# Bringing 1/std of each token to all partitions as a row through DRAM, in place of a transposition on TensorE

## The diff under test

The copy of the transposed x (xTs) is kept as it is, with the std of each token in a 129th column in place of ones. The 1/std goes onto the exponentials instead (ekT, four scaled ScalarE activations in place of one copy). For xh, SyncE stores rstd to DRAM as a row of 512 values, loads that row to all 128 partitions, and GpSimd multiplies x, as it was loaded, by it. The transposition back, its copy and GpSimd's xhT are gone. x is loaded two chunks ahead in place of four.

```diff
+    row_s = nc.dram_tensor("row_scratch", (2, CH), F32).ap()
...
 # SyncE
-                    if S.has(-4):
-                        sp.wait_ge(xT_ps, S.upto(0))
-                        load_a1(*of(b, s + 4))
+                    if S.has(1):
+                        row = row_s[S.slot(1, 2)]
+                        sp.wait_ge(x_rstd, S.upto(1))
+                        settle(sp)
+                        if S.has(3):
+                            sp.wait_ge(xh_sb, S.upto(3))
+                            settle(sp)
+                        sp.dma_start(row.rearrange("(t p) -> p t", p=C), rstd[:, S.slot(1, 4), :], allow_slow_non_contiguous=True).then_inc(
+                            row_st[S.slot(1, 2)], 16)
+                    if S.has(-2):
+                        if S.has(2):
+                            sp.wait_ge(xh_sb, S.upto(2))
+                            settle(sp)
+                        load_a1(*of(b, s + 2))
                     if S.has(A2 - 4):
                         ...
                         load_q(of(b, s - A2 + 4)[1])
+                    if S.has(1):
+                        sp.wait_ge(row_st[S.slot(1, 2)], 16 * S.in_slot(1, 2))
+                        settle(sp)
+                        sp.dma_start(rows[:, S.slot(1, 2), :], row.partition_broadcast(C)).then_inc(row_in[S.slot(1, 2)], 16)
                     if S.has(A2 + 1):
                         sp.wait_ge(x1_sb, S.upto(A2 + 1))
                         store_x1(halves[s >= D + 1], *of(b, s - A2 - 1))
...
 # TensorE
                 if S.has(4):
                     pe.wait_ge(g_res, S.upto(4))
+                    pe.wait_ge(x_std, S.upto(4))
                     pe.wait_ge(ekT_sb, S.upto(4))
                     for t in range(TL):
-                        i = pe.matmul(G, ekT[...], xhT[:, S.slot(4, 4), t, :], ...)
+                        i = pe.matmul(G, ekT[...], xTs[:, S.slot(4, 4), t, :], ...)
...
-                if S.has(1):
-                    pe.wait_ge(ln, S.upto(1))
-                    if S.has(3):
-                        pe.wait_ge(ekT_sb, S.upto(3))
-                    for t in range(TL):
-                        i = pe.transpose(kx_b[:, tile(t)], xhT[:, S.slot(1, 4), t, 0:C], ident[:])
-                    i.then_inc(xh_ps, 1)
...
 # ScalarE
-                if S.has(2):
-                    act.wait_ge(xh_ps, S.upto(2))
-                    if S.has(4):
-                        act.wait_ge(q_ps, S.upto(4))
-                    act.copy(xh[:, S.slot(2, 2), :], kx_b[:]).then_inc(xh_sb, 1)
...
-                    act.copy(ekT[:, S.slot(3, 2), :], kx_b[:]).then_inc(ekT_sb, 1)
+                    act.wait_ge(x_rstd, S.upto(3))
+                    for t in range(TL):
+                        i = act.activation(ekT[:, S.slot(3, 2), t * C:(t + 1) * C], ekT_b[:, t * C:(t + 1) * C], ACT.Copy,
+                                           scale=rstd[:, S.slot(3, 4), t:t + 1])
+                    i.then_inc(ekT_sb, 1)
...
 # GpSimd; the first lines stand at the head of its step
                     pool.tensor_tensor(srstd[:, p, :], veps[:, 2, :], minus_half[:], ALU.pow).then_inc(s_rstd, 1)
+                if S.has(2):
+                    pool.wait_ge(x_in[S.slot(2, 4)], 16 * S.in_slot(2, 4))
+                    if S.has(4):
+                        pool.wait_ge(q_ps, S.upto(4))
+                    pool.wait_ge(row_in[S.slot(2, 2)], 16 * S.in_slot(2, 2))
+                    pool.tensor_tensor(xh[:, S.slot(2, 2), :], xin[:, S.slot(2, 4), :], rows[:, S.slot(2, 2), :], ALU.mult).then_inc(xh_sb, 1)
                 if S.has(4):
                     pool.wait_ge(q_rec, S.upto(4))
...
-                if S.has(1):
-                    ...
-                    pool.tensor_tensor(xhT[:, S.slot(1, 4), :, 0:C], xTs[:, p, :].rearrange("n (t c) -> n t c", c=C),
-                                       rstd[:, p, :].unsqueeze(2).to_broadcast([C, TL, C]), ALU.mult).then_inc(ln, 1)
...
 # VectorE, ahead of the scaling of G
+                if S.has(1):
+                    dve.wait_ge(x_rstd, S.upto(1))
+                    if S.has(5):
+                        dve.wait_ge(g_ps, S.upto(5))
+                    dve.reciprocal(xTs[:, S.slot(1, 4), :, C], rstd[:, S.slot(1, 4), :]).then_inc(x_std, 1)
```

More of the change, by code:

```diff
@@ L108, in build @@
         x_in = [sem(f"x_in{i}") for i in range(4)]
[L109 to L112, removed]
+        xT_ps, x_bn, xT_sb, x_mv, x_var, x_rstd, x_std = (
+            sem(s) for s in ("xT_ps", "x_bn", "xT_sb", "x_mv", "x_var", "x_rstd", "x_std"))
+        row_st = [sem(f"row_st{i}") for i in range(2)]
+        row_in = [sem(f"row_in{i}") for i in range(2)]
+        xh_sb, k_ps, kc_max, k_max, al_sb, ek_sb, ekT_ps, ekT_sb, g_res, g_ps = (
+            sem(s) for s in ("xh_sb", "k_ps", "kc_max", "k_max", "al_sb", "ek_sb", "ekT_ps", "ekT_sb", "g_res", "g_ps"))
         q_ps, q_max, q_sub, q_exp, q_tot, q_rec, q_nrm, qh_ps, qh_sb = (
@@ L175, in build @@
         mv = sa("mv", [C, 2, TL, 2])
-        rstd = sa("rstd", [C, 2, TL])
+        rstd = sa("rstd", [C, 4, TL])
+        rows = sa("rows", [C, 2, CH])
         w_mean = sa("w_mean", [C, 3])
-        xTs = sa("xTs", [C, 2, CH])
-        xhT = sa("xhT", [C, 4, TL, C + 1])
+        xTs = sa("xTs", [C, 4, TL, C + 1])
         xh = sa("xh", [C, 2, CH])
@@ L212, in build @@
         xT_b, k_b, q_b, o_b, x1T_b = bank[1], bank[2], bank[3], bank[4], bank[5]
-        kx_b, oq_b = bank[6], bank[7]
+        ekT_b, oq_b = bank[6], bank[7]
         o_t, x1T_t = [o_b, k_b], [x1T_b, q_b]
@@ L602, in image @@
                         load_x2(*of(b, s - A2 + 3))
-            for i in range(4):
+            for i in range(2):
                 load_a1(0, i)
@@ L674, in step @@
                     pe.wait_ge(g_res, S.upto(4))
+                    pe.wait_ge(x_std, S.upto(4))
                     pe.wait_ge(ekT_sb, S.upto(4))
                     for t in range(TL):
-                        i = pe.matmul(G, ekT[:, S.slot(4, 2), tile(t)], xhT[:, S.slot(4, 4), t, :], start=False, stop=False,
+                        i = pe.matmul(G, ekT[:, S.slot(4, 2), tile(t)], xTs[:, S.slot(4, 4), t, :], start=False, stop=False,
                                       skip_group_check=True)
@@ L681, in step @@
                     pe.wait_ge(ek_sb, S.upto(3))
-                    if S.has(2):
-                        pe.wait_ge(xh_sb, S.upto(2))
+                    if S.has(4):
+                        pe.wait_ge(ekT_sb, S.upto(4))
                     for t in range(TL):
-                        i = pe.transpose(kx_b[:, tile(t)], ek[:, S.slot(3, 2), tile(t)], ident[:])
+                        i = pe.transpose(ekT_b[:, tile(t)], ek[:, S.slot(3, 2), tile(t)], ident[:])
                     i.then_inc(ekT_ps, 1)
@@ L704, in step @@
                     pe.wait_ge(q_nrm, S.upto(4))
+                    if S.has(5):
+                        pe.wait_ge(qh_sb, S.upto(5))
                     if S.has(A2 + 1):
@@ L835, in step @@
                     act.wait_ge(x_bn, S.upto(0))
-                    if S.has(2):
-                        act.wait_ge(ln, S.upto(2))
-                    act.copy(xTs[:, S.slot(0, 2), :], xT_b[:]).then_inc(xT_sb, 1)
+                    if S.has(4):
+                        act.wait_ge(g_ps, S.upto(4))
+                    act.copy(xTs[:, S.slot(0, 4), :, 0:C], xT_b[:].rearrange("n (t c) -> n t c", c=C)).then_inc(xT_sb, 1)
                 if S.has(3):
@@ L960, in step @@
                     pool.tensor_scalar(veps[:, 0, :], mv[:, p, :, 1], 1e-6, None, ALU.add).then_inc(x_var, 1)
-                    if S.has(2):
-                        pool.wait_ge(ln, S.upto(2))
+                    if S.has(4):
+                        pool.wait_ge(ekT_sb, S.upto(4))
                     pool.wait_ge(x_var, S.upto(0))
-                    pool.tensor_tensor(rstd[:, p, :], veps[:, 0, :], minus_half[:], ALU.pow).then_inc(x_rstd, 1)
+                    pool.tensor_tensor(rstd[:, S.slot(0, 4), :], veps[:, 0, :], minus_half[:], ALU.pow).then_inc(x_rstd, 1)
             def tail(S):
@@ L1014, in _ @@
             chain(dve.memset(thT[:, :, :, C:C + 1], 1.0))
-            for i in range(4):
-                chain(dve.memset(xhT[:, i, :, C:C + 1], 1.0))
             dve.wait_ge(w_in, 8 * 16)
```

## The computation

```python
h = (x - mean_c(x)) / sqrt(var_c(x) + 1e-6)         # layer norm over the channels of a token
q, k, v = split(einsum('bcxy,oc->boxy', h, w_qkv))  # 4 heads of 32
q = softmax(q over a head's 32 channels) * 32**-0.5
k = softmax(k over all tokens of the image)
context = k @ (v / n)^T;  out = w_out @ (context^T @ q) + b_out
x = x + layernorm_c(out) * g
t = tokens(x)                                       # then a recurrent layer on the tokens:
y_t = sigmoid(batchnorm(W @ layernorm(t))_t + V @ y_(t-1));  return t + y
```

## Baseline

| what | value |
|---|---|
| time, median of 3 runs (lowest to highest) | 4873.88 us (4871.43 to 4877.39) |
| the profiled execution's own time | 4873.73 us |
| its span | 4871.9 us |
| busy over the span: PE, VectorE (DVE), ScalarE (ACT), GpSimd (POOL) | 96%, 87%, 80%, 78% |
| busy from 1,500 to 2,500 us: PE, DVE, ACT, POOL | 989.51, 914.97, 849.13, 818.31 us |
| most instructions that run once a step, from 1,500 to 2,500 us | 139 or 140 times |
| DMA engines' mean busy share and bytes moved there | 53%, 147 GB/s |
| to landing (median): load of a 256 KB chunk from x, of one from q_image, store of 128 KB | 2.9, 2.7, 2.1 us |

### One profiled run, no edit

How to read it: one execution, slowest core, us unless ns; L and a number is a source line. 1 busy time by engine, 2 the same in 40 slices (tenths; PEclk the granted TensorE clock), 3 DMA queues, 4 the chain that set the end, 5 groups by cost and what they waited for, 6 DMA issues and landing times. The chain is left out here.

```text
span 4871.9 us, 147190 instructions
## 1 busy us (share of the span) xinstructions
PE 4689.2 (96%) x38254; PEld 4401.2 (90%) x38254; DVE 4238.5 (87%) x13980; ACT 3898.1 (80%) x10332; POOL 3782.9 (78%) x5129
## 2 busy tenths in 40 slices
PE   7899999999999999999999999999988899999996
PEld 6799999999999999999999999999977899999996
DVE  7899999999999999999999999999976788888884
ACT  5688888888888888888888888888867677777774
POOL 5688888888888888888888888888866377777775
PEclk9999999999999999999999999999999899999998
DMA  2255555555555555555555555555548499999999
GB/s 59 87 150 151 150 145 145 149 146 149 145 149 145 148 146 147 146 147 146 147 147 147 147 147 147 147 148 150 150 117 245 147 271 274 274 274 267 267 270 217
DMA packets 1849192, 822.43 MB, mean 169 GB/s; under 512 B 1251680, under 2 KB 1776864, under 8 KB 1844576
## 3 DMA queue, kind: packets, MB, share of 16 engines
q1 hardware_dynamic: 1844704, 818.82, 63.4%
q10 hardware_dynamic: 4224, 1.05, 0.1%
HBM read 415.96 MB, written 269.48 MB: 141 GB/s over the span
## 5 line engine op out<-in xcount | busy, mean ns | idle before, releaser
L531 POOL TENSOR_TENSOR x_t<-x_t,y 128x512 f32<-128x512 f32 x512 | 777.6, 1544 | 292.8 <-ACT y L447 292.8
L447 ACT ACTIVATE y<-bank,zbias 128x128 f32<-128x128 f32 x2112 | 775.5, 367 | 258.2 <-PE bank L424 75.6
L424 PE MATMUL bank<-y,VT 128*128 128x128 f32 x4216 | 878.4, 290 | 0.8 <-ACT y L447 0.7
L406 PE MATMUL bank<-th_t,WzT 128*128 128x128 f32 x4224 | 822.4, 277 | 41.5 <-DVE th_t L482 41.1
L701 PEld LDWEIGHTS bank<-WqT,xh 128*128 128x128 f32 x4096 | 538.4, 192 | 245.3 <-issue 245.3
L482 DVE TENSOR_TENSOR th_t<-x_t,bank 128x512 f32<-128x512 f32 x528 | 545.8, 1034 | 169.6 <-PE bank L406 119.1
L406 PEld LDWEIGHTS bank<-th_t,WzT 128*128 128x128 f32 x4224 | 645.4, 194 | 45.9 <-issue 26.7
L850 ACT ACTIVATE onT<-bank,orstd 128x128 f32<-128x128 f32 x1920 | 547.3, 368 | 137.9 <-POOL orstd L942 137.4
L424 PEld LDWEIGHTS bank<-y,VT 128*128 128x128 f32 x4216 | 629.5, 188 | 9.8 <-ACT y L447 2.2
L832 ACT ACTIVATE thT<-bank,srstd 128x128 f32<-128x128 f32 x1920 | 547.3, 368 | 81.0 <-POOL srstd L923 51.5
L964 POOL TENSOR_TENSOR rstd<-veps,minus_half 128x4 f32<-128x4 f32 x512 | 530.8, 1037 | 76.4 <-POOL veps L960 1.9
(11 more groups left out here) (147 smaller groups left out, 11446.5 us busy)
## 6 DMA issues: line engine op xcount, KB each, us to landing
x_t<-x_scratch SPq DMA_DIRECT2D x34, 4096.0 KB, 15.1
xin<-in_x SPq DMA_DIRECT2D x512, 256.0 KB, 2.9
qin<-q_image SPq DMA_DIRECT2D x512, 256.0 KB, 2.7
x2in<-in_x SPq DMA_DIRECT2D x512, 256.0 KB, 2.9
out<-x_t SPq DMA_DIRECT2D x248, 512.0 KB, 7.6
x_scratch<-x1o SPq DMA_DIRECT2D x768, 128.0 KB, 2.1
x_scratch<-x1o SPq DMA_DIRECT2D x512, 64.0 KB, 1.8
r_t<-r_scratch SPq DMA_DIRECT2D x68, 64.0 KB, 2.0
```

The lines of the kernel that those rows point to most:

```text
L406: i = pe.matmul(z_b[c][g % 2][:, u * CC:(u + 1) * CC], WzT[:], th_t[c][:, g % 2, u, :], start=(u == 0), stop=False, skip_group_check=True)
L424: pe.matmul(z_b[c][g % 2][:, u * CC:(u + 1) * CC], VT[:], last, start=False, stop=(u == GS - 1), skip_group_check=True).then_inc(pre_ps[c], 1)
L447: act.activation(y[c][:, g % RING, u, :], z_b[c][g % 2][:, u * CC:(u + 1) * CC], ACT.Sigmoid, bias=zbias[:]).then_inc(y_sb[c], 1)
L531: pool.tensor_tensor(dst, dst, y[c][:, g % RING, :, :].rearrange("p u q -> p q u"), ALU.add).then_inc(slot_free[c], 1)
```

## Measured

The edit cost 63.9% of the run time.

The changed kernel takes 7987.41 us (median of 4 runs, 7970.82 to 8004.15) against 4874.14 us: a ratio of 1.6387, 95% interval 1.6343 to 1.6431. It is slower, as forecast, but by 3,113 us where 376 were forecast; the range ended at 5,490.

The account below looks back on a forecast made before the run. A loop through TensorE, VectorE and GpSimd was to bound the step at 8.0 us, 0.8 above 7.17; over about 471 steps that adds 377 us to the time before, giving 5,250 us, range 5,190 to 5,490.

Parts of the forecast that it names:

- slower, as forecast: Whole kernel: slower with chance 0.88, same 0.03, faster 0.09.
- the loop: Between 240 and 3,600 us: K matmul, ncmax, smv, srstd, xh, next K matmul sum to 8.0 us against 7.17.
- the removed transposition: TensorE: four transpositions fewer, 0.44 us a step, 225 us over 512 steps if TensorE alone decided; saving not seen.
- the row's trip through DRAM should hide: SyncE's store and load of the row: land in 2.1 and 2.7 us, within about 11 from rstd to use.
- xh's multiplication: GpSimd, in the loop: 1.04 us like its present multiplication; at 1.54 the loop is 8.5 us, the time 5,490.
- the hops around it: In the loop, after xh: a hop to TensorE, estimated at 0.1 us.

## Review

### Why the prediction was wrong

**What the time went into.** The main cause is the store of the row: 512 values of 4 bytes, written side by side into 2 KB of DRAM by 512 packets. With the same 512 packets set 64 bytes apart (and another row of the same size loaded) the kernel took 5384.68 us, with 128 packets of 16 bytes 5390.84 us, and as changed 7987.41 us. About 2,600 of the 3,113 us are this one placement. The rest of the row's trip is about 45 us: with the store and the load left out altogether the kernel took 5339.74 us. That is still 467 more than the 4872.78 before, and this part is a loop between engines: with GpSimd's multiplication for xh moved ahead in that kernel it took 4708.73 us, so the loop costs 631 us and the removed transposition gives 167 back.

**The step that failed: "the row's trip through DRAM should hide".** The prediction allowed the trip 11 us, from rstd to its use, and summed a store of 2.1 us (what the stores of 128 KB take to land) and a load of 2.7. The store of 2 KB measured 10.3 us at the median: SyncE issued one at 2016.42 us and could issue the load that waits for it at 2027.02. In 1,000 us SyncE waited 408.9 us for it. The row load took 4.2 us (median of the page's landing times); store and load together overran the 11 us. The load's part of the error did little harm: with the store quick and the load at 4.1 us the kernel came within 45 us of the one without the trip. What had no term at all in the sum is SyncE's order: the next store is issued behind this store's landing and the load, so the step became 10.6 us from store to load plus 2.4 us of issuing, 13.0 us, and the transfers behind the store were held up as well.

**Not the wait alone, and not the small packets alone.** With the store left as it was, but its landing not awaited ahead of the load (which then read another row), the kernel still took 7286.01 us, and the other transfers behind the store landed in 7 us and more (7.7 us for the row's load, 7.2 us for a store of 128 KB). In the changed kernel ScalarE waited 1,892 us over the span for the loads of q, which the change did not touch. And 512 packets of 4 bytes did no harm when 64 or 512 bytes lay between them: the store landed in 3.1 us. Nor is it the load on the queue: from 20 to 240 us, at 42 GB/s, the load that waits for one such store was issued 11.7 us after it, where with 512 bytes between the values the store landed in 2.1 us. How DRAM or the DMA engines treat neighbouring small writes inside, no run shows; 16-byte packets side by side landed in 2.9 us.

The Trainium skill ("DMA: Bandwidth & Descriptors", Rules for kernel authors) says that a last dimension that is not contiguous becomes one descriptor per element. The traces agree: between 2,000 and 3,000 us the kernel with 4-byte packets 512 bytes apart shows 400,713 packets and the one with 16-byte packets 354,143, a difference of 380 for each of the 122.5 steps, where 512 - 128 = 384 are expected. Counted by size in the packet records, the changed kernel moves 624 packets of 4 bytes a step, the one with 512 bytes between them 632 and the one with 16-byte packets 123 (there no data go in pieces of 4 bytes): the slow store and the quick one have about the same number of small packets.

The same page of the Trainium skill (Specifications) says that transfers under 512 bytes are read, modified and written. By itself that did not decide here: the 4-byte writes 64 bytes apart are as far under 512 bytes as those side by side, and land three times as fast.

**What was right: the loop.** The prediction summed, from the trace before, a chain that GpSimd's new order closes within one step: K matmul, VectorE's reductions, smv, srstd, xh, K matmul, 8.0 us where a step took 7.17. With the row's trip left out the step measured 8.09 us in the timeline (8.16 on average) and the kernel 5,340 us, against a forecast of 5,250. The term that was too small is xh's multiplication, 1.26 us with two full operands and not the 1.04 of the multiplication with a broadcast factor; the hops around it were shorter than summed. So the kernel is slower for the reason forecast, but that reason is 467 of the 3,113 us; the larger part of the slowdown was not in the prediction. That the loop comes from the order alone is shown by moving xh to the head of GpSimd's step in that kernel: 6.8 us a step and 4708.73 us, 0.966 of the time before.

**Where the gain of the removed transposition went.** It is real: TensorE's four transpositions are gone, and with both obstacles out of the way the step is 6.8 us in place of 7.17 (the prediction read 0.44 us for them) and the kernel 3.4% faster than before. That figure is without the row's store and load (xh is then x times one) and says nothing of whether they would fit into a step of 6.8 us; that was not tried. In the change as made, the gain turned into waiting: TensorE's busy share fell from 98.95% to 67% (674.89 of 1,000 us).

**The clock.** The mean granted TensorE clock was 1.00 (the level of 2.4 GHz) before and 0.81 from 2,000 to 3,000 us after. TensorE now stood idle 4.2 us of a step on average; behind one idle stretch of 4.91 us the granted clock was 0.57 from 2,018 to 2,022 us, and 0.50 (the level of 1.2 GHz) from 2,020 to 2,021. The matmul of G took 374 ns in place of 274. In the runs in which the store landed quickly the mean clock over the span was 0.99, as before the change, so the lower clock follows from the waiting. How much of the 2,600 us it adds was not measured by itself.

### What to carry to other kernels

Cost a DMA by how its packets fall at the destination, not by its bytes: a transposing store of 2 KB in 4-byte pieces side by side held up a queue that moved over a megabyte a step, and packets of 16 bytes or a gap of 64 bytes took the harm away. When work moves to another engine, follow the program order of that engine: an instruction put behind a wait can close a loop inside one step that no engine's busy share shows (here 8.16 us a step with TensorE, the busiest, at 85%, and 6.8 us with one instruction moved). A wait on a transfer that the change did not touch (here the load of q) says that the queue is held up, and the transfer to suspect is the one issued ahead of it.

### What the runs showed of the hardware that was not expected

- 512 writes of 4 bytes side by side into 2 KB of DRAM: 10.3 us at the median in the busy queue, 11.7 us from the store to the load that waits for it in one pass at 42 GB/s; 64 or 512 bytes apart 3.1 us; 128 writes of 16 bytes into the same 2 KB 2.9 us.
- While that store was under way, the loads of x and q issued behind it landed in 9.1 us, where before the change they took 2.9 and 2.7.
- With that store in the queue and not awaited, later transfers landed in 7.2 to 7.7 us, and SyncE spent 2.3 us at the median on issuing one such store (4.08 us in one pass), where it spent 0.4 us with the store awaited.
- GpSimd's multiplication of 128x512 fp32 with two full operands took 1.26 to 1.27 us, with a broadcast factor 1.05 us in the same run.
